# First factors copied into PSUM, nine split tiles in place of seven, and their rests formed by GpSimd and VectorE

## The edit

`xa` is copied by ScalarE into a PSUM buffer `xa_ps` of four banks before layer 2 reads it, and `same` into the half of `xa_ps` that the unit's second half has left. For that the sums of both layers are single buffered. Nine tiles are split; the rests of eight are formed by GpSimd, of tile 15 by VectorE. TensorE's part passes and rest passes stand apart, in a fixed order. SyncE issues the stores that GpSimd issued; GpSimd gathers a unit's four pieces after the turn's rests. Weights that are needed only at the start share the product ring. The first head product follows the last unit's second layer.

```diff
-SPLIT = ((2, 3), (5,), (10, 11), (12, 13))
-RESTS = (2, 3, 6, 7)
-GRING = 2
+PART_RING, REST_DVE_RING, REST_POOL_RING, REST_ADD_RING = 5, 1, 4, 0
+PARTS = (0, 2, 4, 6, 8, 10, 12, 15, 14)
+RESTS_DVE = (15,)
+RESTS_POOL = (0, 2, 4, 6, 8, 10, 12, 14)
...
-        x1_ps = pb("x1_ps", [P, 2, N])
-        x2_ps = pb("x2_ps", [P, 2, N])
+        x1_ps = pb("x1_ps", [P, N])
+        x2_ps = pb("x2_ps", [P, N])
+        xa_ps = pb("xa_ps", [P, A_ARR, N])
+        same_ps = xa_ps[:, 1]
+        first_ps = xa_ps[:, 0]
...
+            def form_rest(u, q):
+                pool.wait_ge(s_part, part2(u, q))
+                wait_rest_slot(pool, u, q, RESTS_POOL, REST_POOL_RING)
+                nc.gpsimd.tensor_tensor(rest_pool[:, nth(u, RESTS_POOL, q) % REST_POOL_RING, :], feat2[:, feat_slot(u, q), :],
+                                        part[:, part_slot(u, q), :].bitcast(F32), ALU.subtract).then_inc(s_rest_pool, 1)
...
+            for u in range(GBS):
+                for n in range(NG):
+                    gather(u, n)
+            for t in range(U):
+                form_rest(t, 0)
...
+                form_rest(t, 14)
+                gather(t + GBS, 0)
...
+                gather(t + GBS, 3)
...
-                nc.vector.tensor_tensor(feat1[:, tiles], same[:, u % SS].unsqueeze(1).to_broadcast([P, 2, N]),
+                nc.vector.tensor_tensor(feat1[:, tiles], same_ps.unsqueeze(1).to_broadcast([P, 2, N]),
                                         roll[:, u % BS, tiles], ALU.mult).then_inc(s_pair1, 1)
...
+            def products2(u, p):
...
+                dve.wait_ge(s_xa_ps[i], u + 1)
...
+                for tile in (q, q + 1):
+                    n = u * T2 + MADE[tile] - RING
+                    if n >= 0:
+                        unit, last = n // T2, MADE.index(n % T2)
+                        if last in WHOLE:
+                            dve.wait_ge(s_mult2, mult2(unit, "whole", last))
+                        else:
+                            wait_rest(dve, unit, last)
...
+                nc.vector.tensor_tensor(feat2[:, slot:slot + 2, :], xa_ps[:, i].unsqueeze(1).to_broadcast([P, 2, N]),
+                                        roll[:, u % BS, j:j + 2, :], ALU.mult).then_inc(s_pair2, 1)
...
             for t in range(U):
-                if t + 1 < U:
-                    layer1(t + 1)
-                layer2(t)
+                if 1 <= t < U - 1:
+                    products1(t + 1, 0)
+                products2(t, 0)
+                if 1 <= t < U - 1:
+                    products_far(t + 1)
+                    products1(t + 1, 1)
+                products2(t, 1)
+                if 1 <= t < U - 1:
+                    split_far(t + 1)
+                products2(t, 2)
...
+                products2(t, 7)
+                form_rest(t, 15)
...
+            def copy_xa(u, i):
+                act.wait_ge(s_xa[i], (u + 1) * 16)
+                if i == 1 and u + 1 < U:
+                    act.wait_ge(s_pair1, made1(u + 1, T1 - 1))
...
+                nc.scalar.activation(xa_ps[:, i], xa[:, i], ACT.Copy).then_inc(s_xa_ps[i], 1)
+
+            def copy_same(u):
+                act.wait_ge(s_same[u % SS], (u // SS + 1) * 16)
+                if u >= 2:
+                    act.wait_ge(s_pair2, half2(u - 2, 1))
+                nc.scalar.activation(same_ps, same[:, u % SS], ACT.Copy).then_inc(s_same_ps, 1)
...
+            for t in range(U):
+                round_part(t, 0)
+                if 1 <= t < U - 1:
+                    round_far(t + 1)
+                copy_xa(t, 1)
                 if t >= 1:
-                    drain2(t - 1, first)
...
+                    drain2(t - 1, range(UB))
                 round_part(t, 2)
+                round_part(t, 4)
+                round_part(t, 6)
+                if t + 1 < U:
+                    drain1(t + 1, range(UB))
+                round_part(t, 8)
+                round_part(t, 10)
+                round_part(t, 12)
+                round_part(t, 15)
+                if t + 2 < U:
+                    copy_same(t + 2)
+                if t + 1 < U:
+                    copy_xa(t + 1, 0)
+                round_part(t, 14)
...
             def layer2(u):
-                ps = x2_ps[:, u % 2]
-                if u >= 2:
-                    pe.wait_ge(s_x2, u - 1)
...
+                if u >= 1:
+                    pe.wait_ge(s_x2, u)
+                whole(u, 1)
+                part_pass(u, 0)
+                whole(u, 3)
+                part_pass(u, 2)
+                rest_pass(u, 0)
+                whole(u, 5)
+                part_pass(u, 4)
+                rest_pass(u, 2)
...
+                whole(u, 13)
+                part_pass(u, 12)
+                rest_pass(u, 10)
+                part_pass(u, 15)
+                part_pass(u, 14)
+                rest_pass(u, 12)
+                rest_pass(u, 15)
+                rest_pass(u, 14)
```

More of the change, by code:

```diff
@@ L31 @@
 RING = 8
-SPLIT = ((2, 3), (5,), (10, 11), (12, 13))
-RESTS = (2, 3, 6, 7)
-GRING = 2
[L36 to L39, removed]
+PART_RING, REST_DVE_RING, REST_POOL_RING, REST_ADD_RING = 5, 1, 4, 0
+PAIRS = (0, 1, 2, 3, 4, 5, 6, 7)
+PARTS = (0, 2, 4, 6, 8, 10, 12, 15, 14)
+RESTS_DVE = (15,)
+RESTS_POOL = (0, 2, 4, 6, 8, 10, 12, 14)
+RESTS_ADD = ()
+MULTS = (("whole", 1), ("part", 0), ("whole", 3), ("part", 2), ("rest", 0), ("whole", 5), ("part", 4), ("rest", 2), ("whole", 7), ("part", 6), ("rest", 4), ("whole", 9), ("part", 8), ("rest", 6), ("whole", 11), ("part", 10), ("rest", 8), ("whole", 13), ("part", 12), ("rest", 10), ("part", 15), ("part", 14), ("rest", 12), ("rest", 15), ("rest", 14))
+WHOLE = tuple(q for q in range(T2) if q not in PARTS)
+NP, NW = len(PARTS), len(WHOLE)
+MADE = [2 * PAIRS.index(q // 2) + q % 2 for q in range(T2)]
 BS = 2
@@ L91, in build @@
         split_x = sb("split_x", [P, BANK], F32R)
-        part = sb("part", [P, GRING, 2, N], F32R)
-        rest = sb("rest", [P, GRING, 2, N], F32R)
+        part = sb("part", [P, PART_RING, N], F32R)
+        rest_dve = sb("rest_dve", [P, REST_DVE_RING, N], F32R)
+        rest_pool = sb("rest_pool", [P, REST_POOL_RING, N], F32R)
         w1_sb = sb("w1_sb", [P, T1, P])
-        w1b_sb = sb("w1b_sb", [P, T1, P])
-        w1x_sb = sb("w1x_sb", [P, 2, P])
         w1x_sum = sb("w1x_sum", [P, P])
@@ L117, in build @@
         y_sb = x1[0:1, 0:B]
-        x1_ps = pb("x1_ps", [P, 2, N])
-        x2_ps = pb("x2_ps", [P, 2, N])
-        head_ps = x1_ps[:].rearrange("p a (n b) -> p (a n) b", b=B)
-        top2_ps = x2_ps[:, U % 2].rearrange("p (n b) -> p n b", b=B)
-        y_ps = [x2_ps[0:1, (U - 1) % 2, h * BANK:h * BANK + cols.stop - cols.start] for h, cols in enumerate(HEAD_PARTS)]
+        x1_ps = pb("x1_ps", [P, N])
[3 more added lines that the diff above has]
+        first_ps = xa_ps[:, 0]
+        head_ps = xa_ps[:].rearrange("p a (n b) -> p (a n) b", b=B)
+        top2_ps = x1_ps[:].rearrange("p (n b) -> p n b", b=B)
+        y_ps = [x2_ps[0:1, h * BANK:h * BANK + cols.stop - cols.start] for h, cols in enumerate(HEAD_PARTS)]
         s_ids, s_idx = sem("s_ids"), sem("s_idx")
@@ L135, in build @@
         s_pair1, s_far, s_pair2 = sem("s_pair1"), sem("s_far"), sem("s_pair2")
-        s_part_x, s_split_x, s_part, s_rest = sem("s_part_x"), sem("s_split_x"), sem("s_part"), sem("s_rest")
+        s_part_x, s_split_x = sem("s_part_x"), sem("s_split_x")
+        s_part, s_rest_dve, s_rest_pool = sem("s_part"), sem("s_rest_dve"), sem("s_rest_pool")
+        s_same_ps = sem("s_same_ps")
+        s_xa_ps = [sem(f"s_xa_ps{i}") for i in range(A_ARR)]
         s_mult1, s_mult2 = sem("s_mult1"), sem("s_mult2")
@@ L140, in build @@
         s_y_ps, s_y, s_out = sem("s_y_ps"), sem("s_y"), sem("s_out")
-        def xa_src(i):
-            return x1[i:i + (HG - 1) * HSTEP + 1:HSTEP].unsqueeze(1).to_broadcast([HG, Q, N])
         def stores(unit):
-            return (unit // GBS + (unit % GBS >= EARLY)) * 32
+            return (unit // GBS + 1) * 32
         def made1(unit, tile):
@@ L152, in mult1, with mult2, half2, part2 @@
             return unit * len(MULT1) + (MULT1 if unit else MULT1_FIRST).index(tile) + 1
-        def mult2(unit, q):
-            return unit * T2 + q + 1
+        def mult2(unit, what, q):
+            return unit * len(MULTS) + MULTS.index((what, q)) + 1
         def pair2(unit, p):
-            return unit * PAIRS2 + p + 1
-        def group(unit, k):
-            return unit * len(SPLIT) + k + 1
+            return unit * PAIRS2 + PAIRS.index(p) + 1
+        def half2(unit, i):
+            return max(pair2(unit, p) for p in range(i * B_ARR // 2, (i + 1) * B_ARR // 2))
+        def part2(unit, q):
+            return unit * NP + PARTS.index(q) + 1
+        def nth(unit, order, q):
+            return unit * len(order) + order.index(q)
+        def feat_slot(unit, q):
+            return (unit * T2 + MADE[q]) % RING
+        def part_slot(unit, q):
+            return nth(unit, PARTS, q) % PART_RING
```

(190 more changed lines are left out.)

66 lines of the change are left out of this document (44 added, 22 removed).

## The program it belongs to

```python
e = stack([tbl_f[ids[:, f]] for f in range(32)], axis=1)          # 512 x 32 x 64, float32
def cin(h, h0, W, b):                                             # W: 128 x (H * 32)
    x = einsum('bhd,bmd,ohm->bod', h, h0, W.reshape(128, H, 32)) + b[None, :, None]
    return relu(x)
x1 = cin(e, e, W1, b1)                                            # H = 32
x2 = cin(x1[:, :64], e, W2, b2)                                   # H = 64
z = concatenate([x1[:, 64:], x2], axis=1).sum(axis=-1)            # 512 x 192
h = relu(concatenate([z, dense_ctx], axis=1) @ W_top1 + b_top1)   # 208 -> 512
h = relu(h @ W_top2 + b_top2)                                     # 512 -> 256
y = h @ W_top3
```

## Baseline

| what | value |
|---|---|
| median of 3 runs | 1102.29 us |
| profiled execution, its time and its span | 1103.56 us, 1101.8 us |
| granted TensorE clock, mean | 0.997 |
| busy, share of span: TensorE / VectorE / ScalarE / GpSimd | 97% / 91% / 50% / 29% |
| chain that ended last, by engine | TensorE 94%, VectorE 2%, DMA 2% |
| VectorE, two tiles of products of layer 2 (L330) | 2287 ns each, 256 of them |
| VectorE, rest of two tiles / of one tile (L314) | 2.28 us / 1.22 us |
| ScalarE, rounding of two tiles / of one (L375) | 1.91 us / 1.06 us |
| ScalarE, drain of 16 samples, layer 1 (L384) | 4.86 us in the chain at 31.23 us |
| first turn whose chain is TensorE alone begins at | 69.80 us |
| second layer's last TensorE work ends at | 1087.70 us |
| first head product of the first 480 samples on TensorE | 6.4 us, from 1056.03 us |

### One profiled run, no edit

How to read it: one execution, slowest core, us unless ns; L and a number is a source line. 1 busy time by engine, 2 the same in 40 slices (tenths; PEclk the granted TensorE clock), 3 DMA queues, 4 the chain that set the end, 5 groups by cost and what they waited for, 6 DMA issues and landing times.

```text
span 1101.8 us, 10385 instructions
## 1 busy us (share of the span) xinstructions
PE 1070.9 (97%) x3144; PEld 583.4 (53%) x3144; DVE 1005.8 (91%) x522; ACT 550.7 (50%) x2222; POOL 316.2 (29%) x193
## 2 busy tenths in 40 slices
PE   2799999999999999999999999999999999999999
PEld 1355555555555555554555555555555555555555
DVE  3699999999999999999999999999999999999972
ACT  0445555544456554456554455554445645445634
POOL 6889888899989000000000000000000000000000
PEclk9899999999999999999999999999999999999999
DMA  7976555667655556654456654446664445665300
GB/s 229 348 269 250 205 201 216 218 257 257 235 196 193 183 207 228 229 181 154 172 181 229 230 204 155 170 161 227 229 223 165 162 158 209 228 229 178 110 20 1
DMA packets 70733, 217.48 MB, mean 197 GB/s; under 512 B 11907, under 2 KB 12676, under 8 KB 70548
## 3 DMA queue, kind: packets, MB, share of 16 engines
q1 hardware_dynamic: 62340, 202.25, 51.2%
q0 software_dynamic: 6976, 12.07, 3.5%
q10 hardware_dynamic: 1360, 2.49, 0.6%
HBM read 174.82 MB, written 8.39 MB: 166 GB/s over the span
## 4 chain that ended last, share of the span: by engine, by line
PE 94%; DVE 2%; DMA 2%; issue 1%; ACT 0%; POOL 0%; SPq 0%; DVEq 0%
PE x_ps L465 92%; DVE feat L330 1%; PE x_ps L472 1%; PE x_ps L524 1%; DMA xa<-x 1%; DVE rest L314 1%; DMA roll<-rows 1%; ACT x L384 0%; PE x_ps L515 0%; PE x_ps L514 0%; POOL gathered L174 0%; DMA gathered<-in_table,idx 0%; DMA rows<-gathered 0%; DMA offs_sb<-in_offs 0%; PE x_ps L532 0%
## 5 line engine op out<-in xcount | busy, mean ns | idle before, releaser
L465 PE MATMUL x_ps<-feat,w_sb 128*128 128x512 f32 x1664 | 742.9, 597 | 27.9 <-DVE feat L290 21.2
L330 DVE TENSOR_TENSOR feat<-xa,roll 128x2048 f32<-128x2048 f32 x256 | 579.5, 2287 | 38.7 <-PE x_ps L465 38.1
L465 PEld LDWEIGHTS x_ps<-feat,w_sb 128*128 128x128 f32 x1664 | 314.5, 191 | 383.4 <-issue 366.5
L375 ACT ACTIVATE part<-feat 128x2048 fp32r<-128x2048 f32 (+1 forms) x128 | 217.2, 1698 | 161.9 <-DVE feat L330 161.9
L174 POOL DMA_INDIRECT gathered<-in_table,idx x128 | 281.5, 2199 | 38.9 <-issue 38.6
L314 DVE TENSOR_TENSOR rest<-feat,part 128x2048 fp32r<-128x2048 f32 (+1 forms) x128 | 258.3, 2018 | 4.8 <-ACT part L375 4.8
L393 ACT ACTIVATE x_ps<-x_ps,b_sb 128x64 f32<-128x64 f32 x512 | 148.3, 297 | 124.0 <-PE x_ps L465 124.0
L465 PE MATMUL x_ps<-part,w_part 128*128 128x512 f32 x448 | 178.7, 480 | 0.0
L384 ACT ACTIVATE x<-x_ps,b_sb 128x64 f32<-128x64 f32 x512 | 153.3, 397 | 3.0 <-PE x_ps L472 3.0
L284 DVE TENSOR_TENSOR feat<-same,roll 128x2048 f32<-128x2048 f32 x62 | 141.7, 2286 | 9.5 <-DMA roll<-rows 9.3
L365 ACT ACTIVATE part_x<-feat_x 128x512 fp32r<-128x512 f32 x32 | 20.2, 632 | 251.0 <-DVE feat_x L296 251.0
(11 more groups left out here) (26 smaller groups left out, 65.2 us busy)
## 6 DMA issues: line engine op xcount, KB each, us to landing
roll<-rows SPq DMA_DIRECT2D x256, 512.0 KB, 6.6
xa<-x SPq DMA_DIRECT2D x62, 512.0 KB, 3.6
same<-rows SPq DMA_DIRECT2D x32, 512.0 KB, 4.2
x_sides<-rows SPq DMA_DIRECT2D x120, 128.0 KB, 5.5
rows<-gathered POOLq DMA_DIRECT2D x60, 128.0 KB, 5.6
gathered<-in_table,idx POOLq DMA_INDIRECT x128, 6.2
w_sb<-in_w SPq DMA_DIRECT2D x1, 1024.0 KB, 5.4
x_sides<-rows ACTq DMA_DIRECT2D x8, 128.0 KB, 7.0
```

Source lines behind the costliest of these rows:

```text
L330: nc.vector.tensor_tensor(feat2[:, slot:slot + 2, :], xa[:, i, :].unsqueeze(1).to_broadcast([P, 2, N]), roll[:, u % BS, j:j + 2, :], ALU.m ...
L375: nc.scalar.activation(part[:, k % GRING, 0:n, :], feat2[:, slot:slot + n, :], ACT.Copy).then_inc(s_part, 1)
L465: last = nc.tensor.matmul(ps[:, c * BANK:(c + 1) * BANK], w, x[:, c * BANK:(c + 1) * BANK], start=start, stop=stop)
```

## Forecast, written ahead of the run

TensorE was taken to bound the kernel, in turns of 32.72 us; 0.65 us less over 31 turns gives 20 us, the start may give 2, the end costs about 1: 1081 us, range 1071 to 1097.

## Timing with the edit

Faster: a run takes 0.89% less time than it did.

The changed kernel takes 1092.88 us (median of 4 runs, 1091.94 to 1093.59) beside 1102.49 us before (median of 4 runs): ratio 0.9911, 95% interval 0.9899 to 0.9923, so 9.6 us less. The profiled execution spans 1091.8 us at a mean granted clock of 0.991 (before 1101.8 us and 0.997). Faster was forecast, by 21 us.

A forecast was written before the change was run, and what follows sets the result against it.

The forecast's parts named there:

- Two more split tiles save 0.65 us a turn: TensorE's steady turn: two more tiles at 1.395 us instead of 1.72 us cut it from 32.72 to 32.1 us.
- GpSimd keeps up; a rest takes at most 3.1 us: GpSimd in a turn: 22 us left after gathers, 2.76 us for each rest; 1024 columns at most about 3.1 us.
- The strongest way to slower: VectorE's traffic slows GpSimd: rests over 4 us, about 45 us a turn, 1450 us; chance of slower 0.16.
- Single-buffered sums cost nothing: Sums of both layers: no cost while the 4.9 us drain fits under layer 1's 7.3 us.
- The head product, no longer ahead of the last unit, costs about 1 us: End of the kernel: the head product, moved from ahead of the last unit, adds about 1 us.
- At the start VectorE's shorter first turn may give 2 us: Start of the kernel: a shorter first turn on VectorE may save 2 us.

## Looking back

### Why the direction and the turn were right and the size was not

The main cause of the measured 9.6 us is the one that was forecast: two more of sixteen tiles go through TensorE as three float32r passes, and the steady turn falls from 32.72 to 32.05 us, 19.4 us in 29 turns, with TensorE the whole chain in both. Half of that is given back at the two ends, 3.2 us at the start and 6.2 us at the end, there in a wait that the single-buffered sums leave bare in the one turn that has no layer 1.

| part of the span | forecast | measured |
|---|---|---|
| start, to unit 2's far tile | -2 us | +3.2 us |
| 29 turns between | -18.9 us | -19.4 us |
| last two turns and head | -0.3 us (two turns -1.3, head +1) | +6.2 us |

The table splits the forecast's 31 turns of 0.65 us into 29 and 2.

- *Two more split tiles save 0.65 us a turn.* Right: 0.67 us. A whole tile was priced at 4 x 0.43 us, a split one at 6 x 0.2325 us, and both paces stayed, though whole, part and rest passes now alternate.

- *GpSimd keeps up; a rest takes at most 3.1 us.* Right, at 2.38 us. The Trainium skill, "GPSIMD Engine Reference", section "Elementwise — side-by-side cycle accounting", gives 4497 ns for a two-input add of 2048 float32 columns; by half of that, an estimate from this page, 1024 columns take 2.25 us, and the trace agrees within 6%.

- *The strongest way to slower: VectorE's traffic slows GpSimd, at about 45 us a turn and 1450 us.* A real danger, which the PSUM copies take away. With layer 2's products reading `xa` from SBUF, and the copies still made, the kernel took 1360.15 us: products 3.99 us in place of 2.28, rests 3.69 in place of 2.38, turns of 40.8 us. The 16% given to slower was meant for this case; it is one run, but its distance from 1092.88 us is far beyond any scatter. The Trainium skill, "GPSIMD Engine Reference", section "Specifications", says that GpSimd shares its SBUF interfaces with VectorE, with contention where a VectorE instruction has two SBUF inputs; this case agrees on both sides, two SBUF inputs (3.99 us) and one (2.28 us).

- *Single-buffered sums cost nothing while the 4.9 us drain fits under layer 1's 7.3 us.* This is the step that failed. It holds in the steady turns, but a unit's layer 1 runs one turn ahead, so the last turn has no layer 1 to put over the drain of unit 30. In that turn TensorE waits 4.91 us, and then runs at half clock, so that the last unit takes 26.95 us in place of some 24.8. With the last unit's sums in the banks that layer 1 had left, and the drain moved behind four roundings, the kernel took 1084.77 us, and the stretch behind unit 31's far tile 72.2 us in place of 79.5: the 7.3 us are shown. They are the larger part of the 11.9 us by which the kernel came out above the forecast 1081 us. With the wait left and filled by five additional multiplications it took 1090.51 us and the last unit 24.82 us, so about 2.1 us of the 7.3 are the clock. The Trainium skill, "TensorE: Matmul & The Clock Gate", section "What's actually happening", says that the throttled clock is the default and activity releases it; the filled gap agrees, at 1.00 in place of 0.50.

- *The head product, no longer ahead of the last unit, costs about 1 us.* Nearly right: the head took 20.75 us (1071.05 to 1091.8) and before 6.44 + 14.10 = 20.54 us. In its old place, between the last two units, its 6.4 us would have stood beside the 4.9 us drain; no run put it back. Before, nothing had to stand there: the sums were double buffered, and the last unit's layer 2 followed without a wait.

- *At the start VectorE's shorter first turn may give 2 us.* The first turn did become shorter, 26.4 us on TensorE (51.12 to 77.51 us, unit 1's last tile of layer 1 and unit 0's layer 2) in place of 29.0 (45.42 to 74.4), but it began 5.7 us later: VectorE waits for the far tile's transfer until 39.49 us before it forms unit 1's first product, which it had formed at 34.37. This term failed too: the forecast did not follow the new order to the first transfers, and the start took 3.2 us more in place of 2 us less. Undoing the order alone measured 1091.03 us, 1.9 us less, which is no more than the start differs without an edit. Together with sums of its own for the last unit it measured 1084.45 us, only 0.3 us less than those sums alone: VectorE then waits 2.89 us for unit 2's rolled tiles, issued only behind the drain of unit 1's layer 1. With these issued earlier as well the kernel took 1082.43 us. Even there unit 2's far tile comes at 79.75 us, beside 79.58 us before the change, so no run showed the 2 us that the start was to give; that this time lies close to the forecast 1081 us is in part luck.

What stays open: without an edit of the start, unit 2's far tile came between 80.93 and 82.82 us in three kernels, so how the start's 3.2 us divide between order, transfers and chance is not shown.

### What to carry to other kernels

Work out a change to a pipelined loop in three pieces, first turns, steady turns and last turns: cover that comes from the next unit's work, here layer 1 over a drain, is missing in the last turn, and a wait of 5 us there also costs the clock. Before elementwise work goes to GpSimd, give VectorE's heavy instructions one PSUM operand (2.28 us a product here, and 3.99 us without), and look for those that keep two SBUF operands. Bringing one thing forward at the start pays only up to the next transfer, so follow the order in which the queues issue.

### What the runs showed of the hardware that was not expected

A short VectorE instruction with two SBUF inputs is stretched by a rest on GpSimd, not only a long one. In the changed kernel `split_x` takes 0.75 us at the start, when no rest is being formed, and 2.3 us in the steady turns; in the last two turns that have one it takes 0.75 us again (at 975.48 and 1007.45 us), with no rest on GpSimd. GpSimd and then VectorE in one turn of the changed kernel:

```profile
526.06 2.36 POOL L216 TENSOR_TENSOR rest_pool<-feat,part 128x1024 fp32r<-128x1024 f32 x1
```

```profile
526.71 2.27 DVE L327 SCALAR_TENSOR_TENSOR split_x<-part_x,minus_sb,feat_x 128x512 fp32r<-128x512 f32 x1
528.90 4.47 DVE L381 TENSOR_TENSOR feat<-xa_ps,roll 128x2048 f32<-128x2048 f32 x2
```

It starts 0.65 us after the rest and ends 0.56 us after the rest's end (528.98 and 528.42 us), as if it had waited for the whole of it. With unit 2's rolled tiles issued earlier, one that began 0.27 us ahead of the rest, beside a gather, ended 0.56 us after the rest's end as well (79.69 and 79.13 us). In the turn above, the product that follows, with a factor in PSUM, is not stretched (4.47 us for two). The gathers, too, were not slow by themselves: 2.2 us each beside VectorE's SBUF products, 0.97 us beside products with a PSUM factor, and 1.64 us when only layer 2's products of the changed kernel read `xa` from SBUF again.
